# Layer-0 attention with transposed scores in a second pass, remainders shared by two engines

### What does this kernel compute?

```python
q = jnp.einsum('bqd,hd->bqh', x, wq).reshape(B, Qlen, N_HEADS, HEAD_DIM)
k = jnp.einsum('bkd,hd->bkh', encoder_hidden_states, wk).reshape(B, Klen, N_KV_HEADS, HEAD_DIM)
v = jnp.einsum('bkd,hd->bkh', encoder_hidden_states, wv).reshape(B, Klen, N_KV_HEADS, HEAD_DIM)
...
scores = jnp.einsum('bhqd,bhkd->bhqk', q, k) / np.sqrt(HEAD_DIM).astype(np.float32)
attn = jax.nn.softmax(scores.astype(jnp.float32), axis=-1).astype(q.dtype)
out = jnp.einsum('bhqk,bhkd->bhqd', attn, v)
```

### What does the change do?

The rows' maxima are now made one group ahead: a first score pass, with the queries on the partitions (`max_scores0`), feeds only VectorE's maximum, in one pair of PSUM banks. The maxima are transposed, split in two and copied by eight DMAs into two further rows of the packed queries, beside rows of ones in the packed keys. A second score pass (`scores0`) puts the keys on the partitions and so subtracts the maximum in the matmul itself. ScalarE takes two exponentials of each tile of 1024, one in fp32 and one rounded. GpSimd makes the remainder of even tiles and VectorE that of odd ones. The values' high parts, remainders and a column of ones stand side by side in one weight tile of 97 columns, so a chunk takes two matmuls. The sums of the rows go through DRAM, and GpSimd scales the output. The first score pass of group 0 runs between the query projections.

```diff
+    def pack_max(g):
+        wait(nm_lo, b * KV0 + g + 1)
+        for j in range(R0):
+            for r, row in ((0, nmh), (1, nml)):
+                sp.dma_start(qp[NK0 + r:NK0 + r + 1, g % 2, j, :].bitcast(F32), row[j:j + 1, :].bitcast(F32)).then_inc(m_packed[g % 2], 16)
+    def store_sum(g, j):
+        wait(low0_out, head0(b, g, j) + 1)
+        sp.dma_start(sum0s[ds(b, 1), g, j * T:(j + 1) * T], low0[VW - 1:VW, j % 2, :]).then_inc(sum0_stored[j % 2], 16)
...
+    def max_scores0(g, i):
+        j, t = i // TT, i % TT
+        if t == 0:
+            pe.wait_ge(q_packed[g % 2][j], b * (KV0 // 2 * 48) + (g // 2 + 1) * 48)
+            if j == 0:
+                pe.wait_ge(k_packed[g % 2], b * (KV0 // 2 * 48) + (g // 2 + 1) * 48)
+                if g == 0:
+                    wait_acc(A_Q0 + 2)
+                else:
+                    pe.wait_ge(nm_lo, b * KV0 + g)
+        pe.wait_ge(mx0_done, b * NT0 + (g * GT + i + 1))
+        for half in range(2):
+            mm = pe.matmul(ps[:, SB0 + half, :], qp[0:NK0, g % 2, j, t * P:(t + 1) * P],
+                           kp[0:NK0, g % 3, half * 512:(half + 1) * 512], start=True, stop=True)
+        mm.then_inc(s0_ready, 1)
+    def turn_max0(g):
+        pe.wait_ge(mx0_done, b * NT0 + (g * GT + GT + 1))
+        for t in range(TT):
+            tr = pe.transpose(ps[0:R0, SB0, t * P:(t + 1) * P], nm0[:, t, :], ident[:, :])
+        tr.then_inc(nm_turned, 1)
...
+            if c == DC - 1:
+                mm.then_inc(g_used, 1)
+            if 2 <= g < 6 and c % 2 == 1:
+                max_scores0(0, (g - 2) * 4 + c // 2)
+        if g == 5:
+            turn_max0(0)
...
-    def scores0(g, par, j, t):
-        a = tile0(b, g, j, t)
-        pe.wait_ge(e_done, a + 1)
-        for half in range(2):
-            mm = pe.matmul(ps[:, 2 * (t % 2) + half, :], qp[:, j, t * P:(t + 1) * P],
-                           kp[:, par, half * 512:(half + 1) * 512], start=True, stop=True)
-        mm.then_inc(s_ready, 1)
...
+    def scores0(g, j, u):
+        n = tile0(b, g, j, u)
+        if j == 0 and u == 0:
+            pe.wait_ge(m_packed[g % 2], b * (KV0 // 2 * 128) + (g // 2 + 1) * 128)
+        pe.wait_ge(exp0_done, n + GT + 1)
+        if u % 2 == 1:
+            pe.wait_ge(lo0_dve, half0(b, g, j, u) + (2 * H0 + 1))
+        for i in range(2):
+            c = 2 * u + i
+            mm = pe.matmul(ps[:, st_bank(u) + i, :], kp[0:NK0 + 2, g % 3, c * P:(c + 1) * P],
+                           qp[0:NK0 + 2, g % 2, j, :], start=True, stop=True)
+        mm.then_inc(st_ready, 1)
+    def pv0(g, j, u):
+        if u == 0:
+            pe.wait_ge(o0_free, head0(b, g, j) + (H0 + 1))
+            if j == 0:
+                pe.wait_ge(vw_ready, b * KV0 + g + 1)
+        if u % 2 == 0:
+            pe.wait_ge(lo0_pool, half0(b, g, j, u) + (NACC + 1))
+        else:
+            pe.wait_ge(lo0_dve, half0(b, g, j, u) + (2 * H0 + 2))
+        for i in range(2):
+            c, m = 2 * u + i, slice(i * T, (i + 1) * T)
+            pe.matmul(ps[0:VW, OB0[j % 2], :], vw[:, g % 2, c, 0:VW], ph0[:, u, m], start=c == 0, stop=False)
+            mm = pe.matmul(ps[0:VW, OB0[j % 2], :], vw[:, g % 2, c, 0:VW], pl0[:, u, m], start=False, stop=c == C0 - 1)
+        mm.then_inc(pv0_done, 1)
+    wait_acc(A_Q0 + 8)
+    pe.wait_ge(vw_ready, b * KV0 + 1)
+    pending = []
+    for g in range(KV0):
+        more = g + 1 < KV0
+        for i in range(GT):
+            if more and i < 12:
+                max_scores0(g + 1, turned0(i))
+            scores0(g, i // UT, i % UT)
+            pending.append((g, i // UT, i % UT))
             if len(pending) > LAG0:
                 pv0(*pending.pop(0))
-        if j == R0 - 1 and t == 1:
-            pe.wait_ge(p_lo, chunk0(b, g, j, 4) - 3 + (NPT + 1))
-            broadcast_rinv(RB0, lambda i: rwide[:, i, :], rwide_done, b * KV0 + g + 1, unit0(b, g))
-    def group0(g, par, more, m):
-        pending = [(g, 0, 0), (g, 0, 1)]
-        for j in range(R0):
-            for t in range(TT):
-                if j > 0 or t > 0:
-                    step0(g, par, j, t, more, m, pending)
-        if more:
-            step0(g + 1, 1 - par, 0, 0, True, m + par, pending)
-            while pending[0][1] == R0 - 1:
-                pv0(*pending.pop(0))
-        else:
-            for step in pending:
-                pv0(*step)
-    wait_acc(A_Q0 + 8)
-    packed(b * KV0, 0, 0, b * (KV0 // 2))
-    for t in range(TT):
-        scores0(0, 0, 0, t)
-    step0(0, 0, 0, 0, True, b * (KV0 // 2), [])
-    with pe.Fori(0, KV0 // 2 - 1) as r:
-        group0(r * 2, 0, True, b * (KV0 // 2) + r)
-        group0(r * 2 + 1, 1, True, b * (KV0 // 2) + r)
-    group0(KV0 - 2, 0, True, b * (KV0 // 2) + KV0 // 2 - 1)
-    group0(KV0 - 1, 1, False, b * (KV0 // 2) + KV0 // 2 - 1)
+            if more and i < 12 and i % 3 == 2:
+                max_scores0(g + 1, turned0(i) + 1)
+            if more and i == 12:
+                turn_max0(g + 1)
+    for step in pending:
+        pv0(*step)
...
+    def exp0(g, j, u):
+        n = tile0(b, g, j, u)
+        k = st_bank(u)
+        s = ps[:, k:k + 2, :].rearrange("p a n -> p (a n)")
+        sc.wait_ge(st_ready, n + 1)
+        sc.wait_ge(pv0_done, n + 1)
+        if u % 2 == 0:
+            sc.activation(e0[:, u // 2, :], s, ACT.Exp)
+            sc.activation(ph0[:, u, :], s, ACT.Exp).then_inc(exp0_done, 1)
+        else:
+            sc.activation(ph0[:, u, :], s, ACT.Exp)
+            sc.activation(s, s, ACT.Exp).then_inc(exp0_done, 1)
+    def low_out0(g, j):
+        sc.wait_ge(pv0_done, tile0(b, g, j, UT - 1) + (1 + UT))
+        sc.wait_ge(sum0_stored[j % 2], sum0_count(b, g, j) - 16)
+        sc.copy(low0[VR:VW, j % 2, :], ps[VR:VW, OB0[j % 2], :]).then_inc(low0_out, 1)
...
+    for g in range(KV0):
+        for i in range(GT):
+            exp0(g, i // UT, i % UT)
+            if i == UT - 1 and g > 0:
+                low_out0(g - 1, R0 - 1)
+            elif i % UT == UT - 1 and i > UT:
+                low_out0(g, i // UT - 1)
+            if i == 13 and g + 1 < KV0:
+                split_max0(g + 1)
+    for t in range(2):
+        sc.wait_ge(act0_done, b * KV0 + t + 1)
+        a_split(t, G_WO0 + t)
+    low_out0(KV0 - 1, R0 - 1)
...
+    def lo0(g, j, u):
+        po.wait_ge(exp0_done, tile0(b, g, j, u) + (GT + 3))
+        lo(pl0[:, u, :], e0[:, u // 2, :], ph0[:, u, :]).then_inc(lo0_pool, 1)
+    def scale0(g):
+        po.wait_ge(rb0_landed, b * (KV0 * 64) + (g + 1) * 64)
+        po.tensor_tensor(act[:, g, :], act[:, g, :], rb0[:, :], ALU.mult).then_inc(act0_done, 1)
+    for g in range(KV0):
+        for j in range(R0):
+            for u in range(0, UT, 2):
+                lo0(g, j, u)
+                if j == 1 and u == 0 and 0 < g < KV0 - 1:
+                    lay_values(g + 1)
+                if j == 2 and u == 2 and g > 0:
+                    scale0(g - 1)
+    scale0(KV0 - 1)
...
+    def max0(g, i):
+        j, t = i // TT, i % TT
+        v.wait_ge(s0_ready, b * NT0 + (g * GT + i + 1))
+        v.tensor_reduce(nm0[:, t, j:j + 1], ps[:, SB0:SB0 + 2, :].rearrange("p a n -> p (a n)"), X, ALU.max,
+                        negate=True).then_inc(mx0_done, 1)
+    def split_max0(g):
+        v.wait_ge(nm_hi, b * KV0 + g + 1)
+        lo(nml[:, :], ps[0:R0, SB0, :], nmh[:, :]).then_inc(nm_lo, 1)
...
+    def lo0(g, j, u):
+        k = st_bank(u)
+        v.wait_ge(exp0_done, tile0(b, g, j, u) + (GT + 3))
+        lo(pl0[:, u, :], ps[:, k:k + 2, :].rearrange("p a n -> p (a n)"), ph0[:, u, :]).then_inc(lo0_dve, 1)
+    def fold0(g, j):
+        v.wait_ge(low0_out, head0(b, g, j) + 1)
+        v.tensor_tensor(act[j * HD0:(j + 1) * HD0, g, :], ps[0:HD0, OB0[j % 2], :], low0[VR:VR + HD0, j % 2, :],
+                        ALU.add).then_inc(o0_free, 1)
+    def invert0(g):
+        v.wait_ge(sum0_landed, b * (KV0 * 16) + (g + 1) * 16)
+        v.reciprocal(inv0[:, :], sum0[:, :]).then_inc(inv0_done, 1)
+    for g in range(KV0):
+        more = g + 1 < KV0
+        for i in range(GT):
+            if more and i < 12:
+                max0(g + 1, turned0(i))
+            if i == 0 and g > 0:
+                lo0(g - 1, R0 - 1, UT - 1)
+            elif i % 2 == 0 and i > 0:
+                lo0(g, (i - 1) // UT, (i - 1) % UT)
+            if more and i < 12 and i % 3 == 2:
+                max0(g + 1, turned0(i) + 1)
+            if i == UT - 1 and g > 0:
+                fold0(g - 1, R0 - 1)
+            elif i % UT == UT - 1 and i > UT:
+                fold0(g, i // UT - 1)
+            if i == 8 and g > 0:
+                invert0(g - 1)
+            if more and i == 13:
+                split_max0(g + 1)
+    lo0(KV0 - 1, R0 - 1, UT - 1)
+    for t in range(2):
+        a_split(t, X_WO0 + t)
+    fold0(KV0 - 1, R0 - 1)
+    invert0(KV0 - 1)
```

More of the change, by code:

```diff
@@ L48 @@
 NG = 102
[L49 to L52, removed]
+NU = H1
+NTILE = H1 * TT
+NCHUNK = H1 * C1
+UT = C0 // 2
+GT = R0 * UT
+NT0 = KV0 * GT
+VR, VW = 2 * HD0, 3 * HD0 + 1
```

(147 more changed lines are left out.)

183 lines of the change are left out of this document (54 added, 129 removed).

### Where does the old version spend its time?

The page is one execution under the profiler, slowest core; times in us unless marked ns, Lnnn a source line. Parts: engine busy times, 40 slices in busy tenths (PEclk is TensorE's granted clock), DMA queues, the critical chain, the costliest instruction groups (busy, mean ns, idle before and its releaser), DMA issues.

```text
span 3893.2 us, 55744 instructions
## 1 busy us (share of the span) xinstructions
PE 3725.6 (96%) x18944; PEld 3034.1 (78%) x18944; DVE 2198.8 (56%) x2716; ACT 1866.7 (48%) x2999; POOL 695.7 (18%) x341
## 2 busy tenths in 40 slices
PE   8999999899999999999889999998999999999998
PEld 7788888787787787787777888887877877877876
DVE  4788842256455455455547888423564554554555
ACT  3677731345355354354236777313553553543542
POOL 5000063200200200201240000632002002002012
PEclk9999999999999999999999999999999999999999
DMA  5111142500201111100251111414002111111002
GB/s 169 41 35 32 40 145 68 171 17 22 82 29 38 55 33 51 43 28 22 66 179 42 35 32 37 148 65 173 17 24 81 33 38 52 33 52 42 28 22 76
DMA packets 182891, 233.40 MB, mean 60 GB/s; under 512 B 15185, under 2 KB 123729, under 8 KB 182609
## 3 DMA queue, kind: packets, MB, share of 16 engines
q1 hardware_dynamic: 182608, 229.80, 18.5%
HBM read 179.41 MB, written 33.55 MB: 55 GB/s over the span
## 4 chain that ended last, share of the span: by engine, by line
issue 63%; PE 22%; POOL 14%; DVE 1%; ACT 0%; POOLq 0%; DVEq 0%; ACTq 0%
POOL gl L1172 8%; PE ps L667 5%; PE ps L544 4%; PE ps L546 4%; PE ps L545 4%; POOL qwl L1172 4%; PE ps L652 3%; POOL cl L1172 2%; POOL x L1225 0%; PE ps L610 0%; DVE pl L1272 0%; POOL rstd L1186 0%; ACT ph L945 0%; PE ps L696 0%; DVE nmax L1368 0%
## 5 line engine op out<-in xcount | busy, mean ns | idle before, releaser
L945 ACT ACTIVATE ph<-ps 128x512 fp32r<-128x512 f32 x1280 | 757.1, 599 | 953.3 <-PE ps L667 953.2
L1272 DVE TENSOR_TENSOR pl<-ps,ph 128x512 fp32r<-128x512 f32 x1280 | 864.2, 685 | 472.4 <-ACT ph L945 472.1
L667 PEld LDWEIGHTS ps<-ident,e 128*128 128x128 f32 x5120 | 627.2, 141 | 182.3 <-ACT e L1010 24.9
L667 PE MATMUL ps<-ident,e 128*128 128x128 f32 x5120 | 756.5, 274 | 6.6 <-ACT e L1102 5.8
L1478 DVE TENSOR_REDUCE nmax<-ps 128x1 f32<-128x1536 f32 x256 | 449.9, 1758 | 378.3 <-PE ps L546 378.3
L1172 POOL TENSOR_TENSOR gl<-graw,gh 128x1024 fp32r<-128x1024 f32 (+1 forms) x204 | 420.5, 2062 | 1197.7 <-ACT gh L945 1197.6
L945 ACT ACTIVATE gh<-graw 128x1024 fp32r<-128x1024 f32 (+1 forms) x204 | 188.6, 925 | 681.7 <-PE ps L546 639.7
L1102 ACT ACTIVATE e<-ps,nmax 128x1536 f32<-128x1536 f32 x256 | 394.0, 1539 | 88.7 <-DVE nmax L1478 88.7
L1272 DVE TENSOR_TENSOR al<-act,ah 128x512 fp32r<-128x512 f32 x90 | 206.8, 2297 | 305.8 <-ACT ah L945 305.6
L1172 POOL TENSOR_TENSOR qwl<-qraw,qwh 128x1024 fp32r<-128x1024 f32 x64 | 152.5, 2382 | 1265.3 <-ACT qwh L945 1265.3
L544 PE MATMUL ps<-ph,v1h 128*128 128x512 f32 x768 | 336.1, 438 | 34.4 <-DVE pl L1272 29.7
(11 more groups left out here) (167 smaller groups left out, 5967.6 us busy)
## 6 DMA issues: line engine op xcount, KB each, us to landing
graw<-in_wo_dram SPq DMA_DIRECT2D x80, 512.0 KB, 3.3
qraw<-in_wq_dram SPq DMA_DIRECT2D x64, 512.0 KB, 4.1
craw<-in_ctxT_dram SPq DMA_DIRECT2D x32, 512.0 KB, 3.5
graw<-in_w_kv_dram SPq DMA_DIRECT2D x48, 256.0 KB, 2.6
graw<-in_wq_dram SPq DMA_DIRECT2D x16, 512.0 KB, 4.7
kp<-k0s SPq DMA_DIRECT2D x64, 128.0 KB, 2.6
qp<-qh SPq DMA_DIRECT2D x128, 64.0 KB, 2.0
qp<-ql SPq DMA_DIRECT2D x128, 64.0 KB, 2.0
```

The source lines that it names most:

```text
L667: tr = pe.transpose(ps[:, bank, t * P:(t + 1) * P], e[:, t, c * P:(c + 1) * P], ident[:, :])
L945: return sc.activation(o, i, ACT.Copy, scale=scale)
L1272: return v.tensor_tensor(o, i, h.bitcast(F32), ALU.subtract)
```

### How fast was the old version?

| what | value |
|---|---|
| time, median of 3 | 3896.27 us (3896.02 to 3897.29) |
| span of the profiled execution | 3893.2 us |
| TensorE busy, whole span | 3725.6 us, 96% |
| VectorE busy | 2198.8 us, 56% |
| ScalarE busy | 1866.7 us, 48% |
| GpSimd busy | 695.7 us, 18% |
| 250 to 430 us (inside the attention of layer 0): TensorE, VectorE, ScalarE, GpSimd busy | 178.91, 158.55, 141.20, 2.47 us of 180 |
| granted TensorE clock there | 1.00 |
| DMA of queries into `qp`, issue to landing | 2.0 us, median |

### Did it help?

New time over old: 1.0351, so slower.

The changed kernel takes 4033.76 us (median of 4 runs, 4030.59 to 4035.31), against 3896.15 us before: 1.0351 times as long, 95% interval 1.0337 to 1.0366, or 137.6 us more. The profiled execution's span is 4028.7 us.

The account below looks back on a forecast made before the run. Neither TensorE nor ScalarE but the maxima's chain, remainders and DMAs were to pace groups at about 45.5 us. Last group's gain of 9 us against edges of 9 and 7 us: 7 us more a batch, 14 in all, 3911 us; range 3825 to 4000.

Parts of the forecast that it names:

- The bound of each engine: Attention of layer 0, per group: TensorE has 128 matmuls, 30 us, ScalarE 36 us in all; neither sets the pace.
- The pace of a group: Attention of layer 0: maxima, remainders, last tiles and DMAs hold the next group to about 45.5 us; seven groups unchanged.
- chain of 16 maxima: First score pass, one pair of banks: matmuls, wait, maximum and back take 2.0 us; sixteen in 12 tiles, 32 us.
- the last four tiles: End of a group's 16 tiles, after the maxima: they bring the group to some 39 us.
- the twelve tiles: Tiles of a group beside which the sixteen maxima run: 32 us, stretched by VectorE's remainders to about 34 us.
- The DMAs of the maxima: After the fourteenth tile: eight issues of 0.55 us, 2.0 us to land, holding the next group to about 45.5 us.
- The last group: Last group of the attention of layer 0: gains 9 us while the other seven stay unchanged.
- The edges: Group 0's first pass adds 9 us to the query projections; row sums through DRAM hold GpSimd, about 7 us of wait.
- The rival: Maxima and DMAs hide behind ScalarE, groups take 40 us, time 3830 us; faster by over 0.2% had chance 0.40.

### Why was the prediction wrong?

**The bound of each engine: right.** The forecast was that without transposes of the exponentials TensorE has 30 us of work in a group of one key-value head, ScalarE 36 us, and that neither sets the pace. In the changed kernel TensorE is busy for 132 of 180 us, ScalarE for 110.

**The pace of a group: the step that failed.** The forecast was a group of 45.5 us, unchanged from 45.1 us, for seven of eight groups. It took 54.3 us. Over two batches of seven groups that is 129 us more than before, of 137.6 us, and 123 us more than forecast, which is the whole miss of 4033.8 us against 3911 us. The other misses nearly cancel. The forecast was summed from the chain of 16 maxima through one pair of PSUM banks (2.0 us each, 32 us, beside the first twelve of a group's 16 tiles), VectorE's remainders (to 34 us for the twelve), the last four tiles, and the DMAs of the maxima. The chain is the right mechanism and the main cause: with the first pass and the maxima left out for groups 1 to 7, the kernel took 3866.4 us and not 4033.8 us, less than the 3896 us before. The term that was mis-sized is that of the twelve tiles: in the trace they took 42.0 us and not 34 us, while the rest of a group took 12.3 us and not 11.5 us. The sum of the twelve tiles left out two things.

- *VectorE's order.* The addition of a head's two halves, 0.68 us long, had no term in the sum. It stood before the next maximum and waited for a copy that ScalarE makes only behind two exponentials: 27.3 us of such waits in 200 us, or 7.4 us a group. Moved one tile later, with nothing else changed, the kernel took 3962.5 us, 71 us less. The twelve tiles then took 38.1 us. A part of this gain may have come by the clock, which rose to 0.90; with the pauses filled in both kernels, so that the clock was 0.97 and 0.99, the move was worth 56 us.
- *TensorE's clock.* The sum had every matmul at 0.23 us. TensorE now pauses, and the granted clock was 0.84 in the stage (250 to 430 us) where it had been 1.00. The timeline of the changed kernel shows a drop and its end:

```profile
263.91 0.73 PE L727 MATMUL ps<-kp,qp 96*128 96x512 f32 x2 [1.65 <-DVE nm L1472]
264.48 0.94 PE L793 MATMUL ps<-qp,kp 98*128 98x512 f32 x2
265.22 0.63 PE L809 MATMUL ps<-ph,vw 128*97 128x512 f32 x1
265.64 0.63 PE L810 MATMUL ps<-pl,vw 128*97 128x512 f32 x1
...
268.36 0.39 PE L809 MATMUL ps<-ph,vw 128*97 128x512 f32 x1
268.59 0.39 PE L810 MATMUL ps<-pl,vw 128*97 128x512 f32 x1
```

Behind two pauses of 1.7 us, matmuls start 0.43 us apart and not 0.23 us, from 264.8 to about 268 us. The granted clock is 0.50 from 265.0 to 267.8 us, and 1.00 from 268.3 us. Matmuls of zero weights laid into the pauses alone brought the clock to 0.97 and the time to 3998.4 us, 35 us less; on top of the moved addition they gave 20 us.

With both taken away the kernel took 3942.2 us at clock 0.99 and 47.9 us a group, and the twelve tiles took 35.3 us. The two terms are thus 92 us of the miss of 123 us. The other 31 us are about the 2.4 us a group that still lie over 45.5 us: 1.3 us in the twelve tiles and 1.1 us behind them. Which waits make up these was not tested; with the addition moved and no fill, the stretch behind the twelve tiles took 11.5 us, as forecast.

One step of the sum does not come out of its own numbers: the last four tiles were to bring a group from 34 to 39 us, but at ScalarE's 36 us for 16 tiles they end at 43 us. The 45.5 us do not hang on it, since the DMAs start behind the fourteenth tile, which ends at 38.5 us at that pace.

**The DMAs of the maxima: right in kind, their worth not settled.** Eight issues and the landing were forecast to hold the next group, and TensorE waited 1.3 to 3.0 us for them at seven group starts. With two DMAs for eight the median fell by 15 us only, with single executions 3 to 38 us faster.

**The last group: mis-sized.** It was to gain 9 us, at ScalarE's 36 us, and took 43.4 us. Without maxima of a next group, TensorE still waited up to 2.4 us for the remainder of an odd tile before it could reuse the tile's banks: ScalarE, VectorE and TensorE take turns on one pair of banks. This is read from the trace; no run changed it.

**The edges: small.** The first pass between the query projections was to cost 9 us and cost 12 us (the stage begins at 123.50 us and not at 111.10 us). The way of the last row sums through DRAM was to cost 7 us; the wait found behind it, at the output projection's third chunk, was 2.1 us. The kernel before took 370.2 us from its first scores to the output projection, 9.4 us more than eight groups of 45.1 us; the forecast did not count that these fall away.

**The rival.** Groups of 40 us behind ScalarE, and 3830 us, needed maxima and DMAs to be hidden. Only the kernels without the maxima of seven groups of eight came near, with 42.4 us a group, and 41.9 us with fill.

What the low clock could cost is an estimate from the same traces. With the clock at 1.00 or 0.50, a mean of 0.83 from 200 to 400 us is 0.50 for a third of the time; if the group paid half of each such microsecond, that would be 9 us of its 54.3 us, and the clock of 0.97 with the pauses filled would cost under 2 us of 51.3 us. The runs show 3.0 us between the two with the maxima's chain, and 0.5 us (42.4 to 41.9 us a group, clock 0.84 to 0.95) without it: the estimate gives more than the runs gave back. Two reasons are likely, and the runs do not part them: where TensorE waits for others, slower matmuls take up time that it would have waited, and the fills that raised the clock were work of their own.

### What carries over to other kernels?

When a change takes the full engine's work away, the next pace is set by a chain through buffers and queues, and each step of it has to be priced by when its inputs are there, not by its duration. In each engine's order, look for the instruction that waits for another engine's late work, and put it behind what the chain needs next; here one addition of 0.68 us, one tile too early, cost 71 us, or 56 us with the clock kept high. A second pass that makes its result in one pair of banks is a serial chain however much time the engines have left.

### What did the runs show of the hardware?

GpSimd's remainders (2381 ns for a tile of 128 x 1024) did not disturb VectorE's, which has one operand in PSUM. Of the 128 such remainders of VectorE in the changed kernel, 32 overlap one of GpSimd's, by up to 1.19 us, and took 1224 to 1226 ns; all 128 took 1201 to 1227 ns. VectorE's maxima, from PSUM alone, took 1214 to 1226 ns where they lie wholly inside a remainder of GpSimd. With both operands in SBUF, VectorE's instructions took longer beside GpSimd's. Two of VectorE's subtractions for the output projection in the kernel before the change, the first with GpSimd idle and the second beside GpSimd's work:

```profile
474.94 0.68 DVE L1272 TENSOR_TENSOR al<-act,ah 128x512 fp32r<-128x512 f32 x1
...
499.43 2.48 DVE L1272 TENSOR_TENSOR al<-act,ah 128x512 fp32r<-128x512 f32 x1 [2.97 <-ACT ah L945]
```

The same 128 x 512 elements took 0.68 and 2.48 us, and four in a row beside GpSimd took 2.47 to 2.48 us. Of the 90 such subtractions in that kernel's trace, the six with GpSimd idle took 0.68 to 0.69 us and the 84 that overlap its work 1.97 to 2.48 us. No run changed GpSimd's part alone.

Added work made a kernel faster three times: the fills took 35 us from the changed kernel, 20 us from the one with the addition moved, and 11 us from the one with the maxima of one group (9 to 11 us, since the kernel before ran 1.8 us faster beside it). The kernel with two DMAs had the widest spread of single executions, 35 us, where the others had 3 to 14 us. Why was not tested.
